# Second-layer biases of three MLPs: from a product on TensorE to an addition on VectorE

### Which function is being tuned?

```python
# first mixture: 4 experts, hidden width 128
for ei in range(4):
    hh = gelu(x @ W1[ei] + b1[ei])
    out = out + g[..., None] * (hh @ W2[ei] + b2[ei])
...
# plain MLP: hidden width 256
x = x + gelu(x_ @ fc1_w + fc1_b) @ fc2_w + fc2_b
...
# second mixture: 8 experts, hidden width 256
for e in range(8):
    h = gelu(xf @ W1[e] + b1[e])
    out = out + w_dense[:, e:e + 1] * (h @ W2[e] + b2[e])
```

### What was edited?

The product of ones with the bias parts is taken out, and the first down matmul of a step opens the output bank. The bias is loaded in float32 to all 128 partitions, and VectorE adds it: in the two mixtures as it reads the bank (bias added first, then a new operation multiplies by the gate, then the sum as before), in the plain MLP by a second addition after the bank is read. The splitting on GpSimd and the copy on VectorE are gone.

```diff
-            for p in (0, 32, 64):
-                for off, src in (...):
-                    load(b2_all[p:p + 1, off:off + n], src.rearrange("(a n) -> a n", a=1), "b2_in")
+            for off, src in (...):
+                load(b2_all[:, off:off + n], src.rearrange("(a n) -> a n", a=1).broadcast_to([P, n]), "b2_in")
...
-            seq_(pool.memset(b_early, 0.0))
-            loaded(pool, "b2_in")
...
-            pool.wait_ge(sem("b_parts_made"), 1)
...
-                    pool.wait_ge(sem("parts_made"), 1)
+                    pool.wait_ge(sem("b_index_made"), 1)
...
-            dve.wait_ge(sem("b_parts_made"), 1)
-            dve.tensor_copy(b_parts, b_early)
-            dve.memset(ones_b, 1.0).then_inc(sem("parts_made"), 1)
+            dve.memset(flags[:, 13:14], 0.0).then_inc(sem("b_index_made"), 1)
...
+                        bias = rep(b2[:, e * D:(e + 1) * D], TB)
                         if not gated:
                             dve.tensor_tensor(dst, dst, part, ALU.add).then_inc(sem(f"{name}_taken"), 1)
+                            dve.wait_ge(sem(f"{name}_taken"), k + 1 + free)
+                            dve.tensor_tensor(dst, dst, bias, ALU.add).then_inc(sem(f"{name}_added"), 1)
                             continue
...
-                        dve.tensor_tensor(mo, part, g_, ALU.mult).then_inc(sem(f"{name}_taken"), 1)
+                        dve.tensor_tensor(mo, part, bias, ALU.add).then_inc(sem(f"{name}_taken"), 1)
                         dve.wait_ge(sem(f"{name}_taken"), k + 1 + free)
+                        dve.tensor_tensor(mo, mo, g_, ALU.mult).then_inc(sem(f"{name}_gated"), 1)
+                        dve.wait_ge(sem(f"{name}_gated"), k + 1)
                         if e:
                             dve.wait_ge(sem(f"{name}_added"), k)
                         dve.tensor_tensor(dst, dst, mo, ALU.add).then_inc(sem(f"{name}_added"), 1)
...
                         pe.wait_ge(sem(f"{name}_taken"), c * n_steps + e + 1)
-                        pe.matmul(o[:, 0:TB * D].rearrange("p (t d) -> p t d", d=D), ones_b,
-                                  b2[:, e * D:(e + 1) * D].unsqueeze(1).broadcast_to([P, TB, D]),
-                                  start=True, stop=False, skip_group_check=True)
                     pe.wait_ge(sem(f"{name}_hid"), g + 1)
                     for t in range(TB):
                         ins = pe.matmul(o[:, t * D:(t + 1) * D], hid[:, g % 4, t * P:(t + 1) * P], w2[:, s, :],
-                                        start=False, stop=(k == HB - 1), skip_group_check=True)
+                                        start=(k == 0 and t == 0), stop=(k == HB - 1), skip_group_check=True)
```

More of the change, by code:

```diff
@@ L184, in tower_program @@
         head_st = sb("head_st", [P, 2, 3, AH])
[L186 to L190, removed]
         hot_any = iota_lo[:, :, :].rearrange("p r l -> p (r l)")
@@ L259, in _ @@
             load(w2_0[:, :, :], m0_w2.rearrange("e h d -> h e d"), "moe0_w_in")
-            for p in (0, 32, 64):
-                for off, src in ((0, m0_b2.rearrange("e d -> (e d)")), (E0 * D, fc2_b),
-                                 ((E0 + 1) * D, m1_b2.rearrange("e d -> (e d)"))):
-                    n = src.shape[0]
-                    load(b2_all[p:p + 1, off:off + n], src.rearrange("(a n) -> a n", a=1), "b2_in")
+            for off, src in ((0, m0_b2.rearrange("e d -> (e d)")), (E0 * D, fc2_b),
+                             ((E0 + 1) * D, m1_b2.rearrange("e d -> (e d)"))):
+                n = src.shape[0]
+                load(b2_all[:, off:off + n], src.rearrange("(a n) -> a n", a=1).broadcast_to([P, n]), "b2_in")
             load(w_rot[:, :], rot.rearrange("a d h i -> (a d) (h i)"), "lsh_w_in")
@@ L290, in _ @@
             sp.wait_ge(sem("out_written"), 16)
-        LOADS = {"tokens_in": 4, "attn_w_in": 2, "gat_w_in": 6, "b2_in": 9, "moe0_w_in": 4, "lsh_w_in": 8,
+        LOADS = {"tokens_in": 4, "attn_w_in": 2, "gat_w_in": 6, "b2_in": 3, "moe0_w_in": 4, "lsh_w_in": 8,
                  "fc_w_in": 4, "moe1_w_in": 6, "edges_in": 1}
@@ L907, in _, with mlp_sum @@
             mlps = [24]
-            def mlp_sum(acc, n_steps, gated, name):
+            def mlp_sum(acc, b2, n_steps, gated, name):
                 mlps[0] += 1
@@ L930, in mlp_sum @@
                         dve.tensor_tensor(dst, dst, mo, ALU.add).then_inc(sem(f"{name}_added"), 1)
[L931 to L936, removed]
+                dve.wait_ge(sem(f"{name}_added"), n_steps * (N // CH))
+            loaded(dve, "b2_in")
+            mlp_sum(h, b2_all[:, 0:E0 * D], E0, True, "moe0")
             layer_norm(xn[:, :, :], h[:, :, :])
@@ L1022, in _ @@
             dve.memset(flags[:, 10:11], 0.0).then_inc(sem("x_ready"), 1)
-            mlp_sum(xn, 1, False, "fc")
+            mlp_sum(xn, b2_all[:, E0 * D:(E0 + 1) * D], 1, False, "fc")
             seq_(dve.tensor_tensor(h[:, :, :], h[:, :, :], xn[:, :, :], ALU.add))
@@ L1032, in _ @@
             top2(lg, E1)
-            mlp_sum(h, E1, True, "moe1")
+            mlp_sum(h, b2_all[:, (E0 + 1) * D:NB2], E1, True, "moe1")
             dve.memset(flags[:, 12:13], 0.0).then_inc(sem("h_final"), 1)
@@ L1392, in warm_up, with mlp @@
                     mm(bank[7][:, :], hot_any[:, 0:P], hot_any[:, 0:512])
-            def mlp(w1, w2, b2, n_steps, HB, name):
+            def mlp(w1, w2, n_steps, HB, name):
                 nb = n_steps * HB
@@ L1430, in _ @@
             loaded(pe, "moe0_w_in")
-            pe.wait_ge(sem("parts_made"), 1)
             pe.wait_ge(sem("sums_taken"), 1)
@@ L1434, in _ @@
             warm_up(10)
-            mlp(w1_0[:, :, :].rearrange("p e h -> p (e h)"), w2_0, b_parts[:, 0:E0 * D],
-                E0, H0 // P, "moe0")
+            mlp(w1_0[:, :, :].rearrange("p e h -> p (e h)"), w2_0, E0, H0 // P, "moe0")
             pe.wait_ge(sem("x_ready"), 1)
@@ L1508, in _ @@
             warm_up(10)
-            mlp(w1_f, w2_f, b_parts[:, E0 * D:(E0 + 1) * D], 1, HF // P, "fc")
+            mlp(w1_f, w2_f, 1, HF // P, "fc")
             pe.wait_ge(sem("xn_ready"), 3)
@@ L1516, in _ @@
             warm_up(10)
-            mlp(w1_1[:, :, :].rearrange("p e h -> p (e h)"), w2_1, b_parts[:, (E0 + 1) * D:NB2],
-                E1, H1 // P, "moe1")
+            mlp(w1_1[:, :, :].rearrange("p e h -> p (e h)"), w2_1, E1, H1 // P, "moe1")
 _INS = ['x', 'L0_tok_token_W', 'L0_tok_pe', 'L0_attn_Wq', 'L0_attn_Wk', 'L0_ffn_W_gat', 'L0_ffn_att_src',
```

### Where does the old version spend its time?

The page is one execution under the profiler, slowest core; times in us unless marked ns, Lnnn a source line. Parts: engine busy times, 40 slices in busy tenths (PEclk is TensorE's granted clock), DMA queues, the critical chain, the costliest instruction groups (busy, mean ns, idle before and its releaser), DMA issues.

```text
span 1197.7 us, 13333 instructions
## 1 busy us (share of the span) xinstructions
PE 921.5 (77%) x4731; PEld 652.7 (54%) x4734; DVE 815.1 (68%) x2039; ACT 298.0 (25%) x575; POOL 184.1 (15%) x238
## 2 busy tenths in 40 slices
PE   2959999996477777777617917699957568999997
PEld 0745666564365555555514706566634355777775
DVE  5999999999799999999845582366671433222222
ACT  1033232224110000001013421122225333444442
POOL 4400000000377777730000000000000000000000
PEclk9555555555577888887758955555557758999999
DMA  6200000000300011100000000000000000000001
GB/s 179 47 0 1 1 0 1 1 0 1 19 9 9 9 9 8 9 5 1 1 1 1 1 0 1 0 1 1 0 1 1 1 0 1 1 1 1 1 1 36
DMA packets 31794, 10.69 MB, mean 9 GB/s; under 512 B 27054, under 2 KB 31345, under 8 KB 31348
## 3 DMA queue, kind: packets, MB, share of 16 engines
q1 hardware_dynamic: 26612, 8.22, 3.4%
q0 software_dynamic: 5120, 1.65, 1.9%
HBM read 8.35 MB, written 1.51 MB: 8 GB/s over the span
## 4 chain that ended last, share of the span: by engine, by line
PE 59%; DVE 34%; issue 3%; ACT 2%; POOL 0%; DVEq 0%; POOLq 0%; ACTq 0%
PE bank L1180 37%; PE bank L1418 13%; DVE pairs L781 7%; DVE spread L843 4%; PE bank L1239 3%; DVE spread L796 3%; PE bank L1191 2%; DVE xn L809 2%; DVE dst_g L813 2%; PE bank L1413 2%; PE bank L1473 2%; DVE hotb_hi L783 2%; DVE tmp L465 1%; DVE stat L460 1%; DVE stat L469 1%
## 5 line engine op out<-in xcount | busy, mean ns | idle before, releaser
L1418 PE MATMUL bank<-w,spread 128*128 128x64 f32 x1280 | 152.7, 271 | 2.1 <-ACT spread L1142 2.1
L1418 PEld LDWEIGHTS bank<-w,spread 128*128 128x128 f32 x1280 | 150.8, 192 | 2.5 <-ACT spread L1142 2.5
L926 DVE TENSOR_TENSOR mout<-bank,gate 128x256 f32<-128x256 f32 x96 | 40.8, 425 | 163.7 <-PE bank L1418 163.1
L1351 PE MATMUL bank<-spread 128*128 128x320 f32 (+12 forms) x320 | 110.8, 513 | 31.0 <-DVE spread L843 31.0
L1142 ACT ACTIVATE spread<-bank,b 128x512 f32<-128x512 f32 x160 | 101.1, 684 | 132.5 <-PE bank L1180 132.4
L1351 PEld LDWEIGHTS bank<-spread 128*128 128x128 f32 x320 | 72.0, 242 | 65.6 <-DVE spread L843 35.7
L400 POOL DMA_INDIRECT arena<-tab_src,e_idx x104 | 100.6, 967 | 31.7 <-issue 31.7
L1180 PE MATMUL bank<-xT,w 64*128 64x512 f32 x320 | 90.6, 645 | 0.0
L520 DVE TENSOR_TENSOR arena<-arena 128x512 f32<-128x512 f32 (+1 forms) x121 | 89.5, 739 | 0.4
L521 DVE TENSOR_TENSOR arena<-arena 128x512 f32<-128x512 f32 (+1 forms) x121 | 89.5, 740 | 0.0
L781 DVE TENSOR_SCALAR pairs<-iota_lo,arena 128x128 bf16<-128x128 bf16 x512 | 87.8, 275 | 0.0
(11 more groups left out here) (309 smaller groups left out, 1429.7 us busy)
## 6 DMA issues: line engine op xcount, KB each, us to landing
spread<-in_x SPq DMA_DIRECT2D x1, 2048.0 KB
e_idx<-in_L_ffn_edge_index SPq DMA_DIRECT2D x1, 2048.0 KB, 11.3
arena<-tab_src,e_idx POOLq DMA_INDIRECT x104, 2.4
w<-in_L_ffn_W SPq DMA_DIRECT2D x3, 512.0 KB, 7.5
out_h<-h SPq DMA_DIRECT2D x1, 1024.0 KB, 6.2
x<-tab_src,e_idx POOLq DMA_INDIRECT x56, 2.4
w<-in_L_ffn_W SPq DMA_DIRECT2D x3, 128.0 KB, 9.1
tab_src<-src_rows SPq DMA_DIRECT2D x1, 320.0 KB, 7.6
```

The lines of the kernel that those rows point to most:

```text
L926: dve.tensor_tensor(mo, part, g_, ALU.mult).then_inc(sem(f"{name}_taken"), 1)
L1351: ins = pe.matmul(summed(first, end), hot_lo_w[:, g % 3, j, :], spread_w[g % 2][:, j * n_:(j + 1) * n_], start=False, stop=False, skip_gro ...
L1418: ins = pe.matmul(o[:, t * D:(t + 1) * D], hid[:, g % 4, t * P:(t + 1) * P], w2[:, s, :], start=False, stop=(k == HB - 1), skip_group_chec ...
```

### What were the times without the change?

| what | value |
|---|---|
| median of three runs | 1200.56 us |
| profiled execution | 1199.39 us |
| span in the trace | 1197.7 us |
| TensorE matmul busy | 921.5 us (77%) |
| VectorE busy | 815.1 us (68%) |
| ScalarE busy | 298.0 us (25%) |
| GpSimd busy | 184.1 us (15%) |
| chain that ended last | TensorE 59%, VectorE 34%, issue 3%, ScalarE 2% |
| mean granted TensorE clock | 0.705 of full |

### What was expected?

The prediction took TensorE to bound the MLPs, with VectorE becoming the pace in the first. Its terms, -11.4 + 1.5 + 1.4 - 1.5 - 0.5 = -10.5 us, gave 1190.0 us from 1200.56, range 1187 to 1196.

### What happened to the run time?

The edit hardly moved the run time (-0.44%).

Over 20 runs of each kernel, taken together, the changed kernel takes 1197.99 us (1192.55 to 1201.11) and the kernel before 1203.32 us (1200.02 to 1207.49). The ratio is 0.9956 with a 95% interval of [0.9944, 0.9968]: faster by 5.3 us (3.9 to 6.7). The prediction said 1190.0 us with a range of 1187 to 1196: the direction holds, the measured time lies above the range, and the gain is half of the 10.5 us that were forecast.

The account below looks back on a forecast made before the run.

Parts of the forecast that it names:

- The product, forecast to free 11.4 us: In all three MLPs: 104 bias matmuls, each costing its distance to the first down matmul, leave TensorE, saving 11.4 us.
- VectorE's added operation, forecast at 1.5 us of pacing and 1.4 us of later ends: VectorE becomes the pace in the first MLP, giving back 1.5 us; the three MLPs' exposed ends grow 1.4 us together.
- The splitting on GpSimd, forecast at 1.5 us: At the start: without GpSimd's bias splitting, the slowed VectorE operation releases the token product sooner, saving an estimated 1.5 us.
- The copy of the parts, forecast at 0.5 us: Dropping the copy of the bias parts on VectorE was counted as saving 0.5 us.
- The other side, 1223 us: First MLP: added waits stretch VectorE's operations to about 5 us per two steps, losing about 34 us; slower had chance 0.04.

### Why the prediction had the direction and missed the size

The main cause of the gain is at the start of the kernel and not in the MLPs: GpSimd's splitting of the bias no longer holds VectorE up there. With only the splitting taken out of the kernel before, the product still in place, the time fell by 5.4 us (3.6 to 7.2; 4.1 by the medians); the whole change gave 5.3 us (3.9 to 6.7). With the splitting kept and only begun after the token one-hot, VectorE's comparison of all tokens with the rows of the embedding, it fell by 6.3 us. The direction was thus right in good part by luck: the forecast had 11.4 us of gain in the MLPs, where none came, and 1.5 us in the splitting.

In the place the change is named for, almost nothing is left. The stretches of the three MLPs, each from VectorE's first operation in it to the start of what follows, sum to 259.4 us before and 259.8 us after. Taking out the product is worth 2.7 us, the added operation costs 3.1 us.

**The product, forecast to free 11.4 us.** This step failed. The prediction took the distance from the product to the first down matmul, 0.12 us, for its cost (its 11.4 us are 104 times 0.11). But the down matmuls' first weight load, which is float32, ran in that distance: in the trace of before it starts with the product at 1101.77 us, and the first down follows at 1101.89. Without the product it stands alone between the up and the down matmuls, and the 16 downs take 2.00 us instead of 1.90. They take 2.00 us in the kernel before as well, at the first step of the last MLP, where the downs wait for ScalarE after the product and the load is not covered. A product behind up matmuls thus costs 0.02 us (88 of them); behind another down, in the first MLP, by the spacing of starts in the trace, 0.056 us (16 of them): 2.7 us. With the product alone taken out the three MLPs took 2.7 us less and the kernel gained 1.6 us (at most 3.1, not clear of zero). With it widened to 512 columns the kernel lost 10.1 us, 0.10 for each, so TensorE was the pace, as the prediction said, and only the first 256 columns were covered. What the covering is in the engine is inferred from these starts. The Trainium skill, "TensorEngine Tiling (Array Packing)", Key Properties, says that a change of tiling mode drains TensorE. The up matmuls here use 64 rows, the product and the downs 128, and in both kernels the load path idles 0.76 us at that change and starts again some 0.08 us ahead of the last up matmul's shown end, which is modelled (1101.77 and 1101.84 us before, 1103.31 and 1103.39 after). So the traces neither confirm nor exclude a drain, and no run here isolates it; being the same in both kernels, that change does not tell them apart.

**VectorE's added operation, forecast at 1.5 us of pacing and 1.4 us of later ends.** Right in sum, and in part by luck: with the operation taken out of the changed kernel the MLPs were 2.10, 0.45 and 0.58 us shorter, 3.1 us in all, and the median fell by 2.1 us (1.1 by the ratios, whose intervals overlap). The forecast had VectorE set the pace all through the first MLP. It does not: TensorE's period for two steps stayed at 2.99 us with and without the operation, since that period never shrank to the 2.84 us that the prediction had counted on. The 2.10 us come as a backlog at the end, where the downs of the last four steps follow one another without up matmuls, in 3.79 us with the operation taken out, and VectorE's three operations need 1.4 us a step.

**The splitting on GpSimd, forecast at 1.5 us.** The mechanism was named rightly and sized from one execution. In that trace the splitting started at 22.48 us, when VectorE was almost done with its short position operations (it took up the next work at 22.64), and slowed only the few larger ones behind. In the traces of three other kernels with the splitting in the same place (the product taken out, the product widened, and the changed kernel with the splitting put back) the bias landed 0.3 to 0.8 us earlier and VectorE began on the positions 0.7 to 1.1 us later, so that the two met; operations of 0.16 us then last 0.7 to 1.7 us, each until GpSimd's own operation ends, and the one-hot starts at 31.6 to 32.3 us instead of 26.5. TensorE's token products start at 36.3 to 36.5 us in these three, at 31.15 in the trace of before, and at 29.9 to 30.6 in the four traces without the splitting there. The profiled execution, 1199.39 us, was shorter than 56 of 57 runs of the same kernel; it was a poor base for a term that depends on what lands first. The Trainium skill, "SBUF — State Buffer", Who interferes with whom, says that a VectorE operation that uses both its ports, or one with two SBUF inputs beside a GpSimd operation that reads SBUF, shares a port pair with GpSimd as an exclusive lock for a whole instruction; the ends agree to 0.02 us (23.08 and 23.07, 25.89 and 25.87, with the splitting put back).

**The copy of the parts, forecast at 0.5 us.** Under 0.1 us by the two traces: from VectorE's operation ahead of it to TensorE's first transposes of the edge stage 4.22 us before and 4.15 after; VectorE had other waiting to do there.

**The other side, 1223 us.** The way to a slower kernel needed VectorE's three operations to take 2.5 us a step. They took 1.4, as the rows of before said.

With the measured sizes the sum is -2.7 + 3.1 - 5.4 - 0.1 = -5.1 us, beside -5.3 measured. The splitting's size is known to about 2 us only: put back into the changed kernel it cost 3.3 us by the medians, and with that the sum would be -3.0.

### What carries over to other kernels?

A matmul with cheap weights, placed between matmuls with expensive ones, may cost only what its columns exceed the next weight load by (here 0.02 us with 256 columns, 0.10 more with 512); compare the whole period with and without such a load to cover before pricing it by the distance to its successor. When work moves off an engine that shares something with the critical one, look at when the two meet, and do not size it from a single execution: if the start of one hangs on a transfer landing, as here, the profile shows one outcome of a race. Here a wait of two lines, with the product left in TensorE, gave as much as the whole change (1197.07 us beside 1197.99).

### What did the runs show that was not expected?

A GpSimd operation on a single partition of 832 elements held back VectorE operations on 128 partitions: one of four columns, normally 0.16 us, took 0.88 us from 21.81 us in the kernel with the product taken out, with a GpSimd cast of 0.87 us running from 21.80.

```profile
21.62 0.16 DVE L548 TENSOR_TENSOR small<-small 128x4 f32<-128x4 f32 x1
21.81 0.88 DVE L550 SCALAR_TENSOR_TENSOR small<-small 128x4 f32<-128x4 f32 x1
```

```profile
21.80 0.87 POOL L377 CAST x<-b_all 1x832 bf16<-1x832 f32 x1 [5.78 <-DMA b_all<-in_L_ffn_b]
```

And it goes both ways: GpSimd's subtraction of 1x832 took 1.75 us in that trace, beside VectorE's short operations, and 3.68 us in the kernel before, beside VectorE's large ones.
